# Leaving out four rows of products of ones between the rank products of a conditioned two-layer kernel

## The chip, the cores and the metric

The kernel runs on one NeuronCore of a Trainium2 chip. The metric is the device time of one execution in microseconds (us), less is better. The core has TensorE (matrix products, with a sequencer that loads weights and streams columns), VectorE, ScalarE, GpSimd, and SyncE, which here issues most of the DMAs. The engines run their own lists of instructions in order and wait for each other through semaphores.

## The reference, cut to what matters

`x` is (2, 1024, 256). The first layer makes low-rank weights out of the conditioning vector, folds them into two base matrices, and applies those:

```python
c = layernorm(cond) * gamma + beta
h = gelu(c @ W1 + bias1)
w = h @ W2 + bias2
a1, b1, a2, b2 = split(w)            # each (B, 256, 8)
u = einsum('btd,bdr->btr', x, a2)
mid = gelu(x @ base_down + einsum('btr,blr->btl', u, b2))
v = einsum('blr,btl->btr', b1, mid)
x = x + x + mid @ base_up.T + einsum('bkr,btr->btk', a1, v)
```

The second layer is a mixture of experts: a gate takes the mean of x over thirds of the rows, modulated by `mod = silu(cond) @ time_w + time_b`, chooses 2 of 4 experts (256 to 1024 to 256, tanh gelu) for each of the 2 batch elements, and adds their weighted results and that of a shared expert to x.

## The kernel before

x is held transposed, in 4 blocks of 512 rows (`BLOCKS`; 2 for each batch element), each as 2 tiles of 128 channels. Products that need precision are made of three fp32r products with a high and a low part of each operand (`product`, L724 to L726). An fp32 product shows in the trace as two records, an fp32r product as one.

The order of the work on each engine is written out by hand, one function for each engine; semaphores tie them together. The stages on TensorE are:

- 15 products of a 128x128 tile of ones with itself (`spin(15)`, L731), as soon as GpSimd has set the ones. Their result, `SPIN_PS` in `up_ps`, is read by nobody.
- The cond product (L787): 4 products with the normed conditioning vector, 2 columns each, behind the load of `w1s` and `s_cnorm`. ScalarE makes gelu of it (`hcond`, L329), VectorE spreads that into `h_diag` (L478, `s_diag`).
- The rank products of stage 0. Side a (`rank_side_a`, L744) reads chunks 0 and 1 of w and gives, behind a bias row (L735, L737), what ScalarE copies to `lr_a` (L340). Side b (`rank_side_b`) has two halves that read chunks 2 and 3 of w; each also waits for `lr_a`, and ScalarE copies each to `lr_b` (L347). `fold` (L777) multiplies `lr_a` and `lr_b` for a half and a batch element, and VectorE adds the base matrix and splits the sum into `eff_hi` and `eff_lo` (L507 to L512). Between side a and side b stands the mod sum (L797 in the trace), two products of 16 columns.
- `mid_high(blk)` (L821, L822) multiplies the high part of block blk of x, which ScalarE rounds (`x_half`, L351, behind the block's load), with `eff`; `mid_low(blk)` (L830) adds the low part. Between the blocks stand the rank products and folds of stage 1.
- Then `mid_down` for 4 blocks, and from there the experts: 48 steps of an up product and, two steps later, a down product, without a break.

Between the pieces up to the first fold stand further calls of `spin`: three products of ones behind the cond product, two between the chunks of side a, two behind the mod sum, and two behind side b half 0.

SyncE issues the loads in this order: small tables, w chunks 0 and 1, base, w chunks 2 and 3, x blocks 0 and 1, then alternately chunks of the second w and blocks of x, and the experts. Up to the sixth chunk of w none of them waits for an engine; the second base load waits for the cond product (`s_hc`). ScalarE's own order in this stage is: gelu of the cond product, silu, copy of `lr_a`, the two copies of `lr_b`, rounding of x block 0, of x block 1, and then the gelus of block 0.

Of the kernel before, what the change touches and what calls it, by code (L numbers as in the profile page):

```python
# [65 lines left out]
def build(nc, xT, small, w1, aux, w2, base, experts, out):  # L66
# [7 lines left out]
    with ctx:  # L74
# [165 lines left out]
        def free_after(unit, q):  # L240
            return max(i for i, (u, _) in enumerate(VISITS) if u == unit - 2) * PAIRS + q
# [6 lines left out]
        def _(sp):  # L248
# [38 lines left out]
            for n, (unit, blk) in enumerate(VISITS):  # L287
                if unit and (unit - 1) % TOPK == TOPK - 1:
                    for k in range(KT):
                        if n == len(VISITS) - 1 and k == KT - 1:  # L290
                            for i, (_, lo, hi) in enumerate(reversed(PARTS[blk % HALVES])):
                                sp.wait_ge(s_evac, MID_TILES + n * KT + KT + i)
                                sp.dma_start(out[:, blk, k, lo:hi],
                                             x[:, blk, k, lo:hi]).then_inc(s_out, 16)
                        else:
                            sp.wait_ge(s_evac, MID_TILES + n * KT + k + 1)
                            sp.dma_start(out[:, blk, k, :], x[:, blk, k, :]).then_inc(s_out, 16)
# [20 lines left out]
        def _(act):  # L318
# [78 lines left out]
            def x1_half(blk):  # L397
                b, h = divmod(blk, HALVES)
                for k in range(KT):
                    act.wait_ge(s_evac, blk * KT + k + 1)  # L400
                    for i, (_, lo, hi) in enumerate(PARTS[h]):
                        last = a.activation(x_hi[:, blk, k, lo:hi], x[:, blk, k, lo:hi],
                                            ACT.Identity,
                                            accum_out=sums[:, 2 * h + i, k, b:b + 1])
                last.then_inc(s_xhi, 1)
# [314 lines left out]
        def _(pe):  # L720
# [8 lines left out]
            def spin(times):  # L729
                for _ in range(times):  # L730
                    mm(SPIN_PS, ones[:, :], ones[:, :], start=True, stop=True)  # L731
# [15 lines left out]
            def rank_side_a(stage, c):  # L747
                pe.wait_ge(s_w2[stage][c], 16)
                rows_sb = w2s[stage][:, c, :].rearrange("p (g n) -> p g n", n=D)
                for r in range(4 * c, 4 * c + 4):  # L750
                    for k in range(KT):
                        rank_rows(LRA_PS[stage], rows_sb, r, k, (r - 4 * c) * KT + k)
                if c == 1:
                    if stage == 0:
                        pe.wait_ge(s_auxlo, 1)
                    rank_bias(LRA_PS[stage], P + 2 * stage * D, D).then_inc(s_lra, 1)

            def rank_side_b(stage, lh):
                pe.wait_ge(s_w2[stage][2 + lh], 16)
                pe.wait_ge(s_lra_sb, stage + 1)  # L760
                if lh == 1:
                    pe.wait_ge(s_lrb_sb, KT * stage + 1)
                rows_sb = w2s[stage][:, 2 + lh, :].rearrange("p (g n) -> p g n", n=P)
                dst = LRB_PS[stage][:, lh * P:(lh + 1) * P]
                for r in range(RANK):
                    for k in range(KT):
                        rank_rows(dst, rows_sb, r, k, r * KT + k)
                rank_bias(dst, P + (2 * stage + 1) * D + lh * P, P).then_inc(s_lrb, 1)

            def fold(stage, lh, b):  # L770
                pe.wait_ge(s_lra_sb, stage + 1)
                pe.wait_ge(s_lrb_sb, KT * stage + lh + 1)
                if lh == 1:
                    pe.wait_ge(s_effrd, eff_at(stage, 0, b))
                for k in range(KT):
                    at = k * D + lh * P
                    last = mm(EFF_PS[b][:, at:at + P], lr_a[:, b, k * P:(k + 1) * P],  # L777
                              lr_b[:, lh * P:(lh + 1) * P], start=True, stop=True)
                last.then_inc(s_fold, 1)
# [7 lines left out]
                    last = mm(HC_PS[:, n * B:(n + 1) * B], w1s[:, k, n * P:(n + 1) * P],  # L787
                              cnorm[:, k, :], start=k == 0, stop=k == KT - 1)
            last.then_inc(s_hc, 1)
            spin(3)  # L790
            pe.wait_ge(s_diag, 1)
            rank_side_a(0, 0)
            spin(2)
            rank_side_a(0, 1)
            pe.wait_ge(s_modprod, 1)
            for k in range(KT):
                last = mm(MOD_PS, ones[:, :], mod_prod[:, :, k, :], start=k == 0, stop=k == KT - 1)  # L797
            last.then_inc(s_modps, 1)
            spin(2)
            rank_side_b(0, 0)  # L800
            spin(2)
            fold(0, 0, 0)
            rank_side_b(0, 1)
            fold(0, 0, 1)
# [182 lines left out]
```

## Time and profile before

| | us |
|---|---|
| median of 3 runs | 316.27 (316.23 to 316.31) |
| profiled execution, time | 316.27 |
| profiled execution, span from first to last instruction | 314.5 |
| TensorE busy | 309.5 |
| VectorE busy | 139.7 |
| ScalarE busy | 171.5 |

Times in the rows are us from the start of the span, in one profiled execution. A merged row gives the start of its first record and the stretch to the end of its last. TensorE's products are pipelined: a record's end overlaps the start of the next, so how long a group holds the queue is read as the distance between starts. In the page, a digit is a fortieth of the span in tenths; the clock that was granted to TensorE is shown in tenths of its full level. In the rows of short stretches that number is a mean over the stretch, 1.00 for the higher of the two levels and 0.50 for the lower.

### The profile page before, as it was taken

To read this page: it belongs to the slowest core of one execution; us is meant where nothing else is said; L and a number is where in the kernel's file an instruction comes from. 1 tells how busy PE (TensorE), PEld (TensorE's weight loads), DVE (VectorE), ACT (ScalarE), POOL (GpSimd) and SP (SyncE) were. 2 spreads that over 40 slices of the span, in tenths; PEclk is the share of its full clock that TensorE was granted. 3 is DMA by queue.
4 is the path that set the end of the run, shared out by engine and by line. 5 is a ranking of instruction groups with operands and counts; after the bars stand their busy time and mean duration, and the time that the engine had idled before them with its cause. 6 is when DMAs were issued, how large, how long until landed. Compare 5 with 4: busy or idle time off the path is not lost.

```text
span 314.5 us, 3938 instructions
## 1 busy us (share of the span) xinstructions
PE 309.5 (98%) x1546; PEld 254.5 (81%) x1546; DVE 139.7 (44%) x218; ACT 171.5 (55%) x284; POOL 1.4 (0%) x22
## 2 busy tenths in 40 slices
PE   8999999999999999999999999999999999999995
PEld 8776888888888888888888888888888888888884
DVE  2375798847455415337142554143381323322332
ACT  3537698863656544575635665454755354453630
POOL 1000000000000000000000000000000000000000
PEclk9999999999999999999999999999999999999999
DMA  7999500004322400042200224010010000000101
GB/s 282 414 413 418 224 3 0 2 0 147 120 69 67 133 2 0 3 130 70 67 0 0 70 67 134 2 67 0 0 69 0 0 2 0 1 0 2 67 0 67
DMA packets 6514, 24.46 MB, mean 78 GB/s; under 512 B 728, under 2 KB 984, under 8 KB 5472
## 3 DMA queue, kind: packets, MB, share of 16 engines
q1 hardware_dynamic: 6336, 23.92, 20.8%
q10 hardware_dynamic: 160, 0.30, 0.3%
q8 instruction: 12, 0.20, 0.3%
q14 instruction: 6, 0.05, 0.1%
HBM read 22.12 MB, written 2.10 MB: 77 GB/s over the span
## 4 chain that ended last, share of the span: by engine, by line
PE 97%; ACT 1%; DVE 0%; issue 0%; DVEq 0%; POOL 0%; POOLq 0%
PE down_ps L724 15%; PE down_ps L726 15%; PE down_ps L725 15%; PE up_ps L724 14%; PE up_ps L726 14%; PE up_ps L725 14%; PE up_ps L731 3%; PE down_ps L744 2%; PE up_ps L821 1%; PE up_ps L822 1%; PE up_ps L830 1%; PE down_ps L777 1%; ACT x_hi L351 1%; PE down_ps L735 1%; ACT mid_hi L361 0%; PE up_ps L787 0%
## 5 line engine op out<-in xcount | busy, mean ns | idle before, releaser
L690 DVE TENSOR_TENSOR h_lo<-act_out,h_hi 128x1024 fp32r<-128x1024 f32 x48 | 58.8, 1225 | 146.5 <-ACT act_out L373 146.5
L372 ACT ACTIVATE h_hi<-up_ps,bias_sel 128x512 fp32r<-128x512 f32 x64 | 44.2, 690 | 81.6 <-PE up_ps L726 81.3
L724 PE MATMUL up_ps<-x_hi,wa_lo 128*128 128x512 f32 x128 | 49.9, 390 | 0.0
L726 PE MATMUL up_ps<-x_lo,wa_hi 128*128 128x512 f32 x128 | 49.8, 389 | 0.0
L725 PE MATMUL up_ps<-x_hi,wa_hi 128*128 128x512 f32 x128 | 49.8, 389 | 0.0
L726 PE MATMUL down_ps<-h_lo,wa_hi 128*128 128x512 f32 x128 | 49.8, 389 | 0.0
L724 PE MATMUL down_ps<-h_hi,wa_lo 128*128 128x512 f32 x128 | 49.8, 389 | 0.0
L725 PE MATMUL down_ps<-h_hi,wa_hi 128*128 128x512 f32 x128 | 49.8, 389 | 0.0
L373 ACT ACTIVATE act_out<-up_ps,bias_sel 128x512 f32<-128x512 f32 x64 | 43.7, 682 | 0.0
L372 ACT ACTIVATE h_hi<-up_ps,par 128x512 fp32r<-128x512 f32 x32 | 22.0, 689 | 30.4 <-PE up_ps L726 30.2
L725 PEld LDWEIGHTS down_ps<-h_hi,wa_hi 128*128 128x128 f32 x128 | 24.0, 188 | 5.0
L726 PEld LDWEIGHTS up_ps<-x_lo,wa_hi 128*128 128x128 f32 x128 | 24.0, 188 | 5.0
L726 PEld LDWEIGHTS down_ps<-h_lo,wa_hi 128*128 128x128 f32 x128 | 24.0, 188 | 5.0
L724 PEld LDWEIGHTS up_ps<-x_hi,wa_lo 128*128 128x128 f32 x128 | 24.1, 188 | 4.9
L725 PEld LDWEIGHTS up_ps<-x_hi,wa_hi 128*128 128x128 f32 x128 | 24.0, 188 | 5.0
L724 PEld LDWEIGHTS down_ps<-h_hi,wa_lo 128*128 128x128 f32 x128 | 24.0, 188 | 4.9
L724 PE MATMUL up_ps<-x_hi,wb_lo 128*128 128x512 f32 x64 | 24.9, 389 | 0.0
L725 PE MATMUL up_ps<-x_hi,wb_hi 128*128 128x512 f32 x64 | 24.9, 389 | 0.0
L726 PE MATMUL up_ps<-x_lo,wb_hi 128*128 128x512 f32 x64 | 24.9, 389 | 0.0
L724 PE MATMUL down_ps<-h_hi,wb_lo 128*128 128x512 f32 x64 | 24.9, 389 | 0.0
L725 PE MATMUL down_ps<-h_hi,wb_hi 128*128 128x512 f32 x64 | 24.9, 389 | 0.0
L726 PE MATMUL down_ps<-h_lo,wb_hi 128*128 128x512 f32 x64 | 24.9, 389 | 0.0
(131 smaller groups left out, 343.3 us busy)
## 6 DMA issues: line engine op xcount, KB each, us to landing
landing<-experts SPq DMA_DIRECT2D x20, 512.0 KB, 4.1
w<-w SPq DMA_DIRECT2D x8, 1024.0 KB, 14.5
x<-xT SPq DMA_DIRECT2D x4, 512.0 KB, 16.3
yT<-x SPq DMA_DIRECT2D x7, 256.0 KB, 2.0
par<-small SPq DMA_DIRECT2D x1, 313.0 KB, 4.1
w1s<-w ACTq DMA_DIRECT2D x1, 256.0 KB, 4.3
base_w<-base SPq DMA_DIRECT2D x1, 256.0 KB, 8.3
w1s<-base SPq DMA_DIRECT2D x1, 256.0 KB, 20.2
```

The source lines that it names most:

```text
L351: a.activation(x_hi[:, blk, :, :], x[:, blk, :, :], ACT.Identity).then_inc(s_xhi, 1)
L372: a.activation(h_hi[:, g % RING, j, :], src, ACT.Gelu_apprx_tanh, **bias(j))
L373: a.activation(act_out[:, pair % 2, j, :], src, ACT.Gelu_apprx_tanh, **bias(j)).then_inc(s_gelu, 1)
L690: v.tensor_tensor(h_lo[:, g % RING, :, :], act_out[:, g % 2, :, :], h_hi[:, g % RING, :, :].bitcast(fp32), ALU.subtract).then_inc(s_split, 1)
L724: mm(dst, w_lo, v_hi, start=start, stop=False)
L725: mm(dst, w_hi, v_hi, start=False, stop=False)
L726: return mm(dst, w_hi, v_lo, start=False, stop=stop)
L731: mm(SPIN_PS, ones[:, :], ones[:, :], start=True, stop=True)
L735: mm(dst, aux_hi[:, 0:P], aux_hi[:, at:at + n], start=False, stop=False, skip_group_check=True)
L744: return mm(dst[quad:quad + 32, :], h_diag[:, at:at + 32], rows_sb[:, part, :], start=r < 4 and k == 0, stop=False, skip_group_check=True)
L777: last = mm(EFF_PS[b][:, at:at + P], lr_a[:, b, k * P:(k + 1) * P], lr_b[:, lh * P:(lh + 1) * P], start=True, stop=True)
L821: mm(dst, eff_lo[0][:, b, k, n], x_hi[:, blk, k, :], start=k == 0, stop=False)
```

## The change

Four calls of `spin` are taken out of TensorE's list, 9 products of ones in all. The first row of 15, the definition of `spin`, all waits and everything on the other engines stay as they are.

```diff
             last.then_inc(s_hc, 1)
-            spin(3)
             pe.wait_ge(s_diag, 1)
             rank_side_a(0, 0)
-            spin(2)
             rank_side_a(0, 1)
             pe.wait_ge(s_modprod, 1)
             for k in range(KT):
                 last = mm(MOD_PS, ones[:, :], mod_prod[:, :, k, :], start=k == 0, stop=k == KT - 1)
             last.then_inc(s_modps, 1)
-            spin(2)
             rank_side_b(0, 0)
-            spin(2)
             fold(0, 0, 0)
             rank_side_b(0, 1)
             fold(0, 0, 1)
```

On TensorE, from the first row of ones to the end of the mod sum, the two programs differ so (a number behind x counts products; `w_0` is stage 0's w; four lines fewer in the file turn L797 into L795 and, further down, L821 into L817):

```order
 L731 MATMUL up_ps<-ones 128x128 x15
 L787 MATMUL up_ps<-cnorm,w1s 128x2 x4
-L731 MATMUL up_ps<-ones 128x128 x3
-L744 MATMUL down_ps<-w_0,h_diag 32x256 x8
-L731 MATMUL up_ps<-ones 128x128 x2
-L744 MATMUL down_ps<-w_0,h_diag 32x256 x8
+L744 MATMUL down_ps<-w_0,h_diag 32x256 x16
 L735 MATMUL down_ps<-aux_hi 128x256
 L737 MATMUL down_ps<-aux_lo,aux_hi 128x256
```

The two chunks of side a now stand directly behind each other and behind the cond product. In the rows that follow, up to the first fold:

```order
-L797 MATMUL up_ps<-mod_prod,ones 128x16 x2
-L731 MATMUL up_ps<-ones 128x128 x2
+L795 MATMUL up_ps<-mod_prod,ones 128x16 x2
 L744 MATMUL down_ps<-w_0,h_diag 32x128 x16
 L735 MATMUL down_ps<-aux_hi 128x128
 L737 MATMUL down_ps<-aux_lo,aux_hi 128x128
-L731 MATMUL up_ps<-ones 128x128 x2
 L777 MATMUL down_ps<-lr_b,lr_a 128x128 x2
```

Side b half 0 now follows the mod sum directly, and the first fold follows side b half 0. Nothing has changed places otherwise, and VectorE's, ScalarE's and SyncE's lists are the same as before.

## Rows read from the trace of the kernel before

**Rows 1.** The page, parts 1 and 2: busy time by engine; TensorE's granted clock.

```profile
PE 309.5 (98%) x1546; PEld 254.5 (81%) x1546; DVE 139.7 (44%) x218; ACT 171.5 (55%) x284; POOL 1.4 (0%) x22
...
PEclk9999999999999999999999999999999999999999
```

**Rows 2.** The view of waits, TensorE, whole span: line, releaser, total, times, longest.

```profile
PE up_ps L731 <- POOL ones L302: 1.0, 1, 1.0
PE up_ps L821 <- ACT x_hi L351: 0.5, 2, 0.2
```

**Rows 3.** The timeline of TensorE, 0 to 24 us: start, duration, line, tiles, count.

```profile
0.99 6.11 PE L731 MATMUL up_ps<-ones 128*128 128x128 f32 x30 [0.99 <-POOL ones L302]
7.10 1.02 PE L787 MATMUL up_ps<-cnorm,w1s 128*128 128x2 f32 x8
7.98 0.91 PE L731 MATMUL up_ps<-ones 128*128 128x128 f32 x6
8.86 1.09 PE L744 MATMUL down_ps<-w,h_diag 128*32 128x256 f32 x16
9.88 0.71 PE L731 MATMUL up_ps<-ones 128*128 128x128 f32 x4
...
12.44 0.69 PE L731 MATMUL up_ps<-ones 128*128 128x128 f32 x4
13.06 1.12 PE L744 MATMUL down_ps<-w,h_diag 128*32 128x128 f32 x32
...
14.47 0.71 PE L731 MATMUL up_ps<-ones 128*128 128x128 f32 x4
15.02 0.66 PE L777 MATMUL down_ps<-lr_b,lr_a 128*128 128x128 f32 x4
15.62 1.12 PE L744 MATMUL down_ps<-w,h_diag 128*32 128x128 f32 x32
...
18.41 0.50 PE L821 MATMUL up_ps<-x_hi,eff_lo 128*128 128x512 f32 x1 [0.21 <-ACT x_hi L351]
...
20.59 0.39 PE L821 MATMUL up_ps<-x_hi,eff_lo 128*128 128x512 f32 x1
```

**Rows 4.** The timeline of ScalarE, 0 to 24 us.

```profile
12.08 0.84 ACT L340 ACTIVATE lr_a<-down_ps,par 128x256 f32<-128x256 f32 x2 [0.69 <-PE down_ps L737]
14.58 0.28 ACT L347 ACTIVATE lr_b<-down_ps 128x128 f32<-128x128 f32 x1 [1.66 <-PE down_ps L737]
17.13 0.28 ACT L347 ACTIVATE lr_b<-down_ps 128x128 f32<-128x128 f32 x1 [2.27 <-PE down_ps L737]
17.31 1.05 ACT L351 ACTIVATE x_hi<-x 128x1024 fp32r<-128x1024 f32 x1
19.22 1.06 ACT L351 ACTIVATE x_hi<-x 128x1024 fp32r<-128x1024 f32 x1 [0.87 <-DMA x<-xT]
```

**Rows 5.** The timeline of VectorE, 0 to 24 us.

```profile
8.61 0.20 DVE L478 COPY h_diag<-hcond 128x32 f32<-128x32 f32 x1 [1.66 <-ACT hcond L329]
```

**Rows 6.** The timeline of SyncE's DMA issues, third and fourth chunk of w.

```profile
2.72 0.99 SPq L252 DMA_DIRECT2D w<-w  x2
...
3.25 0.47 SPq L252 DMA_DIRECT2D w<-w  x1
```

**Rows 7.** The view of DMA issues, same two: KB each, us to landing.

```profile
w<-w SPq DMA_DIRECT2D x1, 1024.0 KB, 10.2
...
w<-w SPq DMA_DIRECT2D x1, 1024.0 KB, 12.1
```

**Rows 8.** TensorE in short stretches: length, busy, records, granted clock, DMA.

```profile
5.50:6.00 0.50, 0.50 (x4) 1.00 1.08 459
6.00:6.50 0.50, 0.50 (x6) 1.00 0.93 393
...
313.00:314.50 1.50, 0.00 (x0) 0.00 (x0) 0.00 (x0) 0.00 (x0) 0.00 (x0) 0.65 0.13 40
```

**Rows 9.** The timeline of TensorE, its last product.

```profile
310.53 0.39 PE L726 MATMUL down_ps<-h_lo,wa_hi 128*128 128x512 f32 x1
```

## The prediction

> **What bounds the kernel now.** I read the page's shares first. TensorE is busy 309.5 of 314.5 us [rows 1]: the kernel ends when TensorE has got through its list. The view of waits for TensorE's idle time says how little is left: 1.0 us before the first product of ones, and 0.5 us in two waits for x_hi [rows 2]. The last product starts at 310.53 and takes 0.39, so it ends at 310.92 [rows 9]; the 3.6 us behind it are the last result and its store. From the first x_hi product at 18.41 on [rows 3] there is no hole but one wait of 0.2 us, so whatever starts that product earlier or later moves the end by as much, unless a transfer or another engine stops it later. So the question is only what happens between 7 and about 20.6 us, and the reader should see in rows 3 that "busy" there is partly filler.
>
> The filler is 9 products of ones, each shown as two records: 3 at 7.98, 2 at 9.88, 2 at 12.44, 2 at 14.47. Around them stand the cond product (7.10), rank side a, whose first half starts at 8.86, the mod sum, rank side b half 0 (13.06), the first fold (15.02) and side b half 1 (15.62) [rows 3].
>
> **The change, part by part.** It removes 9 instructions (18 records), whose rows read 0.91 + 0.71 + 0.69 + 0.71 = 3.02 us; the ends of products overlap the next, so by the starts of the next rows they hold the queue 0.88 + 0.64 + 0.62 + 0.55 = 2.69 us (8.86 less 7.98, and so on; the second row of rank side a starts at 9.88 + 0.64 = 10.52 in the same way). Nothing is added or moved, no wait and no DMA. If all of it were on the path the end would come 2.69 us earlier; the work is to find what else stood ready.
>
> *Row of 3.* Behind it rank side a needs h_diag. VectorE makes it at 8.61 for 0.20, ready at 8.81, after ScalarE's gelu, after the cond product [rows 5]. Side a started at 8.86 with the filler. That is 0.05 behind h_diag, about what a release takes elsewhere here (x_hi is done at 17.31 + 1.06 = 18.37, and TensorE starts at 18.41 [rows 3, 4]). Worth: 0.00 to 0.05, taken as 0; TensorE simply idles 0.7 us.
>
> *Row of 2 between the chunks.* The second half of side a can start 0.64 earlier. ScalarE's copy to lr_a then starts near 11.45 instead of 12.08 and ends near 12.3 instead of 12.9 [rows 4]. But the next consumer, side b half 0, also needs the third chunk of w. It was issued at 2.72 and took 10.2 us to land: 12.92 [rows 6, 7]. So the gain of 0.64 stops there.
>
> *Row of 2 behind the mod sum.* Side b half 0 starts at 13.06 now; at best at 12.92 plus 0.05, 12.97. These two rows together are worth 0.09, the other 1.17 us turn into TensorE's wait for the transfer: it gets to the end of the mod sum at 12.44 less 0.64, 11.80, and waits there to 12.97.
>
> *Row of 2 behind side b half 0.* lr_b is copied by ScalarE at 14.58, for 0.28 [rows 4]; moved by 0.09 it ends at 14.77. The fold can start at about 14.81 instead of 15.02: a gain of 0.21, 0.09 included. The fold holds TensorE from 15.02 to 15.62, 0.60, so side b half 1 could start at 15.41. Its chunk was issued at 3.25 and took 12.1: landed at 15.35 [rows 6, 7]. Just in time, so the 0.21 stands; the bound by this transfer would be 15.62 less 15.40, 0.22.
>
> *From there to the end.* lr_b half 1 moves from 17.13 to 16.92 and the first x_hi from 17.31 to 17.10 [rows 4]; its x block must be there by then (the trace shows no wait of ScalarE for it, but the second block's does show). The first x_hi product moves from 18.41 to 18.20. The second block of x is the last gate: ScalarE waited for its transfer and rounded it from 19.22 for 1.06, ready at 20.28 [rows 4], and that does not move, since no DMA issue hangs on the removed rows. The first product that needs it starts at 20.59 now [rows 3], so at most 20.59 less 20.32, 0.27 us, can ever pass that point. 0.21 is under it. Behind it, VectorE and ScalarE are fed by TensorE and shift with it.
>
> **Sum.** The profiled execution has a span of 314.5 us and a time of 316.27, so 1.8 lies outside the span, and 316.27 is also the median of the runs. 316.27 - 0.21 = 316.06. Bounds of this sum, as long as TensorE's clock holds: 0 (every release 0.2 later than I read it) and 0.27: 316.0 to 316.27.
>
> **The clock.** The products of ones compute nothing that is used (their tile is read by nobody), so what they do is keep TensorE at work. The page prints 9 for the granted clock in all slices [rows 1], but the rows of products show two speeds: the first 15 of ones take 6.11 us, 407 ns each, the folds' 2 products take 0.60, 300 each with their start, and the row of 3 takes 0.88, 293 each with its start [rows 3]. [...] At the other end the granted clock falls within the last 1.5 us (0.65 mean), between 2.1 and 3.6 us after the last product [rows 8, 9]. With the change TensorE idles 0.7 us from about 8.1, 1.1 from 11.8, 0.4 from 14.4, and a few tenths around 18: about 2.4 us out of 11, and what stands between the holes is small work, products of 2 columns among it [rows 3]. No hole is as long as the one at the end before which the clock fell. That is for the clock holding; that it took over 5 us of unbroken work to win it, and that nothing in this trace shows it held over a stretch with holes, is against.
>
> [...]
>
> **Rivals.**
> A, *the clock falls* (the slower side). The place is side b of stage 0, behind the wait for the third chunk. At the lower level a product of ones took 407 ns against about 220 in the middle of a row at the higher one; I take twice for the products. If the level is low while side b half 0 and the first fold run: side b half 0 up to its lr_b copy takes 1.52 now (13.06 to 14.58) and about 2.3 then, an estimate in which the products double and the releases don't: copy at 15.27, fold from 15.6 for about 0.95, side b half 1 at 16.5 instead of 15.62. All behind it is 0.9 later: 317.2. If the low stretch lies wholly between side a's second half and 12.92 it costs next to nothing, as the transfer ends at 12.92 anyway: 316.1 to 316.3. If it lasts as long as the low stretch at the start, over 5 us, the second half and the first x_hi products are slow too: 2.5 us, 318.8. It can be measured from the point where more than about 0.84 us of doubling stands behind 12.97, since 0.84 less the gain of 0.21 is 0.63.
>
> B, *the transfers bind earlier than I read*. If the third and fourth chunk are usable only at 13.06 and 15.62, nothing is gained: 316.27. For it: all transfers of this stage run on full DMA engines and some tenths of scatter are likely. Against: TensorE has no wait for them in the rows.
>
> C, *more of the 2.69 us is real*. It needs x's second block to land earlier, and the removed products touch no transfer. It would take 0.63 us to be seen as faster, against a cap of 0.27.
>
> **How the numbers follow.** The sum: 0.42. B, between it and 316.27: 0.10. A with a cost that can be measured: 0.42; A hidden behind the transfer: 0.03. C or anything else beyond the cap: 0.03. Two tenths of a per cent is 0.63 us, about what a measurement of this kernel can tell from no change. Faster by over that, under 315.64: 0.03. Within it: 0.55. Slower, over 316.90: 0.42. The likeliest is the sum, 316.06, with a range of its own of 315.95 to 316.35. The range for all reaches into A up to 318.2, leaving out its long version: 315.9 to 318.2.
>
> **What would show it.** In the changed kernel: h_diag at 8.6 and side a at 8.85 as before; TensorE's waits list one of about 0.7 us there, and one of about 0.9 us that ends at about 12.97; lr_b's first copy at 14.5, the fold at 14.8, side b half 1 at 15.4, x_hi from 17.1, first x_hi product at 18.2, second block's at 20.38 or a short wait for x_hi ended at 20.3. Products of 128x512 at 389 to 400 ns from 18 on and a granted clock of 1.0 in each stretch from 7 to 20 us would show the clock held; a granted clock of 0.5 there, side b half 0 over 1.5 us long, or folds at twice 0.60 show A. The forecast is wrong if the clock falls behind 12.9, or if side b half 0 starts later than 13.1.

## The result, and the profile after

The changed kernel took 317.69 us (median of 20 executions) against 316.27 (20 of before): ratio 1.004, 95% interval 1.0021 to 1.006. It is slower, by 0.4%. The forecast was 316.06 and no change. But the median hides what happened: the 20 lie in four groups, and the median falls at the upper edge of one that holds four of them (317.34 to 317.76), between the seven quick executions and the nine slower ones.

With the repeats below there are 34 executions of the changed kernel. Each has a mean granted clock, as a share of the full level:

| mean clock | executions | us, lowest / median / highest |
|---|---|---|
| 0.998 to 1.000 | 11 | 315.70 / 316.03 / 316.29 |
| 0.993 to 0.994 | 7 | 317.34 / 317.52 / 317.76 |
| 0.987 to 0.988 | 11 | 318.29 / 318.47 / 318.60 |
| 0.982 to 0.984 | 5 | 319.51 / 319.76 / 319.93 |

The kernel before, run 113 times beside the experiments, stayed within 315.97 to 316.74 at 0.998 to 1.000. So 23 of 34 executions lost the clock for a while, and 11 kept it and were as fast as forecast.

The profiled execution happens to be of those that kept it (316.11 us, span 314.3). TensorE's timeline, in the columns of [rows 3], answers to that group line by line:

```profile
0.99 6.34 PE L731 MATMUL up_ps<-ones 128*128 128x128 f32 x30 [0.99 <-POOL ones L302]
7.17 0.95 PE L787 MATMUL up_ps<-cnorm,w1s 128*128 128x2 f32 x8
8.85 2.02 PE L744 MATMUL down_ps<-w,h_diag 128*32 128x256 f32 x32 [0.73 <-DVE h_diag L478]
...
11.23 0.62 PE L795 MATMUL up_ps<-mod_prod,ones 128*128 128x16 f32 x4
12.88 1.12 PE L744 MATMUL down_ps<-w,h_diag 128*32 128x128 f32 x32 [1.02 <-DMA w<-w]
...
14.82 0.68 PE L777 MATMUL down_ps<-lr_b,lr_a 128*128 128x128 f32 x4 [0.46 <-ACT lr_b L347]
15.43 1.12 PE L744 MATMUL down_ps<-w,h_diag 128*32 128x128 f32 x32
...
18.22 0.50 PE L817 MATMUL up_ps<-x_hi,eff_lo 128*128 128x512 f32 x1 [0.21 <-ACT x_hi L351]
...
20.41 0.39 PE L817 MATMUL up_ps<-x_hi,eff_lo 128*128 128x512 f32 x1
```

New are the three waits in brackets: 0.73 for h_diag, 1.02 for the third chunk of w, 0.46 for lr_b. The first x_hi product is at 18.22 (18.41 before), the second block's at 20.41 (20.59). The view of TensorE's waits, which had two rows before [rows 2], has five:

```profile
PE down_ps L744 <- DMA w<-w: 1.0, 1, 1.0
PE up_ps L731 <- POOL ones L302: 1.0, 1, 1.0
PE down_ps L744 <- DVE h_diag L478: 0.7, 1, 0.7
PE down_ps L777 <- ACT lr_b L347: 0.5, 1, 0.5
PE up_ps L817 <- ACT x_hi L351: 0.5, 2, 0.2
```

The page [rows 1] has 2.4 us less work for TensorE and the same full clock:

```profile
PE 307.1 (98%) x1528; PEld 252.6 (80%) x1528; DVE 139.7 (44%) x218; ACT 171.3 (55%) x284; POOL 1.4 (0%) x22
...
PEclk9999999999999999999999999999999999999999
```

A reader of this one trace would call the change a gain of 0.16 us. What made it a loss had to be caught in other executions.

### The profile page after: what moved, and what is told of

It is laid out like the page before. It is cut to its first block, busy times and chain, and to the rows that moved or that the text cites. A ratio compares the mean times of both kernels' runs of the same rounds, so it can differ in the third digit from the quotient of the medians.

```text
span 314.3 us, 3902 instructions
## 1 busy us (share of the span) xinstructions
PE 307.1 (98%) x1528; PEld 252.6 (80%) x1528; DVE 139.7 (44%) x218; ACT 171.3 (55%) x284; POOL 1.4 (0%) x22
## 4 chain that ended last, share of the span: by engine, by line
PE 93%; DMA 3%; ACT 1%; SPq 1%; issue 0%; DVE 0%; DVEq 0%
PE down_ps L726 15%; PE down_ps L724 15%; PE down_ps L725 15%; PE up_ps L724 14%; PE up_ps L726 14%; PE up_ps L725 14%; DMA w<-w 3%; PE down_ps L744 2%; PE up_ps L817 1%; PE up_ps L818 1%; PE up_ps L826 1%; PE down_ps L777 1%; ACT x_hi L351 1%; PE down_ps L735 0%; ACT mid_hi L361 0%; ACT act_out L362 0%
## 6 DMA issues: line engine op xcount, KB each, us to landing
w<-w SPq DMA_DIRECT2D x8, 1024.0 KB, 14.6
```

## The experiments

Kernels are named by the four rows of products of ones, in order: behind the cond product, between the chunks of side a, behind the mod sum, behind side b half 0. Before is 3, 2, 2, 2; the changed kernel is 0, 0, 0, 0. "Falls" are executions with a mean clock of 0.995 or less.

### One row left out at a time

```diff
             last.then_inc(s_hc, 1)
-            spin(3)
             pe.wait_ge(s_diag, 1)
```

> Only the row of 3 behind the cond product is left out; the other three rows of 2 stay. Theory 1 (the sum of idle time between 7 and 17 us decides whether the clock falls in an execution): 0.7 of 2.4 us idle is back, so at most a few of the executions fall; most at 316.3, as before. Theory 2 (the one wait ahead of side b half 0, at 12 us, decides): no execution falls, all within 316.1 to 316.8. Theory 3 (any hole can do it, the earliest as well): about as many fall as with all four left out, 13 in 20, and the slow ones at 317.3 to 319.9. On the path the row is worth 0.00 to 0.05 by all three.

0, 2, 2, 2: median 316.49, ratio 1.001 (0.9997 to 1.0022); 3 of 11 fell, and took 317.58 to 317.84. The profiled execution was one of them (317.58), the first sight of the fall. TensorE in short stretches, each line with length, busy time (records), granted clock, DMA share and GB/s:

```profile
6.00:8.00 2.00, 1.49 (x14) 1.00 1.03 434
8.00:9.00 1.00, 0.27 (x6) 0.80 0.95 403
9.00:10.00 1.00, 1.00 (x12) 0.50 1.04 414
10.00:11.00 1.00, 1.00 (x9) 0.50 1.05 444
11.00:12.00 1.00, 1.00 (x8) 0.50 1.04 442
12.00:13.00 1.00, 1.00 (x17) 1.00 0.96 401
```

The clock falls to its lower level, 0.50, within the ninth microsecond and is back at 12. The timeline shows what it was worth:

```profile
0.99 5.59 PE L731 MATMUL up_ps<-ones 128*128 128x128 f32 x30 [0.99 <-POOL ones L302]
7.10 1.02 PE L787 MATMUL up_ps<-cnorm,w1s 128*128 128x2 f32 x8 [0.52 <-DVE cnorm L471]
8.86 1.96 PE L744 MATMUL down_ps<-w,h_diag 128*32 128x256 f32 x16 [0.73 <-DVE h_diag L478]
...
14.46 1.12 PE L744 MATMUL down_ps<-w,h_diag 128*32 128x128 f32 x32
```

The first chunk of side a takes 1.96 where it took 1.09, and side b half 0 starts at 14.46 instead of 13.06, far behind its transfer. Also new: the first row of ones ended 0.52 before the cond product could start. It took 5.59 us instead of 6.11, so in this execution the products came to full speed earlier. So the length of this wait changes from one execution to the next.

```diff
             last.then_inc(s_modps, 1)
-            spin(2)
             rank_side_b(0, 0)
```

> Only the row of 2 behind the mod sum is left out, ahead of side b half 0. Theory 1 (sum of idle time): 0.5 us idle; few or none fall, 316.18 (0.09 from the path). Theory 2 (this wait decides): it is there but only half as long as with all four left out, so some executions fall, at 317.3 or more. Theory 3 (any hole): about 13 in 20 fall.

3, 2, 0, 2: 316.22, ratio 0.9997 (0.9988 to 1.0006), no falls in 11, with a wait of 0.47 us for the third chunk. Theory 2, by which this wait alone decides, does not fit: here it is there and nothing fell, and in the trace without the row behind the cond product the clock fell with no such wait at all.

```diff
             rank_side_b(0, 0)
-            spin(2)
             fold(0, 0, 0)
```

> Only the row of 2 between side b half 0 and the first fold is left out. All theories: the fold starts 0.12 earlier, at 14.90, so the executions that hold the clock take 316.15. Theory 1: none or few fall (0.3 us idle). Theory 2: none fall. Theory 3: about 13 in 20.

3, 2, 2, 0: 316.32, ratio 1.0001 (0.9992 to 1.001), no falls in 11.

```diff
             rank_side_a(0, 0)
-            spin(2)
             rank_side_a(0, 1)
```

> Only the row of 2 between the two chunks of side a is left out. The row behind the mod sum then runs from about 11.8 to 12.4, and a wait of about 0.55 us for the third chunk stands ahead of side b half 0: 316.18 where the clock holds. Theory 1: as without the row behind the mod sum, few or none fall. Theory 2: as there too, some fall. Theory 3: about 13 in 20.

3, 0, 2, 2: 316.3, ratio 1.0002 (0.9993 to 1.0011), no falls in 11. "Any hole will do" (theory 3) is refuted: three kernels with one hole each had no fall in 33. Theory 1 stood, and a fourth had to be tested: that only the first row matters.

### Which rows together

```diff
             rank_side_a(0, 0)
-            spin(2)
             rank_side_a(0, 1)
...
             last.then_inc(s_modps, 1)
-            spin(2)
             rank_side_b(0, 0)
-            spin(2)
             fold(0, 0, 0)
```

> Of the four rows only that of 3 behind the cond product is kept; the three of 2 are left out. Theory 4 (the hole behind the cond product, together with the wait ahead of it, makes the clock fall at about 8.6 us, as the trace without the row of 3 shows; the later holes matter only once it has fallen): no execution falls, 316.06 in all. Theory 5 (the holes add up, and leaving out each of the later rows did nothing because the other two filled in): some of 11 fall, at 317.3 to 318.6.

3, 0, 0, 0: 317.25, ratio 1.0034 (1.0015 to 1.0053); 7 of 12 fell, five to about 317.5, one each to 318.40 and 319.73. Theory 4 is refuted: with the first row alone in place the clock still falls, and 7 of 12 can't be told from the 23 of 34 without it.

```diff
             last.then_inc(s_modps, 1)
-            spin(2)
             rank_side_b(0, 0)
-            spin(2)
             fold(0, 0, 0)
```

> The rows behind the cond product (3) and between the chunks of side a (2) are kept; those behind the mod sum and behind side b half 0 are left out. Theory 4: no falls, 316.06. Theory 5: fewer falls than with only the row of 3, since 0.6 us of the idle time is filled; none to 3 of 11. Where the clock holds, the fold starts at 14.81 and the gain of 0.21 is there in either theory.

3, 2, 0, 0: 316.4, ratio 1.0017 (1.0005 to 1.0029); 4 of 12 fell, all to 317.5 to 317.8. Leaving out either of these two rows alone gave no fall in 11 each; leaving out both gave 4 in 12. That is as theory 5 has it, by which the holes add up; the falls were one more than it allowed for.

### The changed kernel again

All four rows are left out:

```diff
-            spin(3)
...
-            spin(2)
...
-            spin(2)
...
-            spin(2)
```

> The changed kernel once more, to have the trace of an execution in which the clock falls (13 of 20 so far took 317.3 to 319.9, with a mean clock of 0.982 to 0.994, the others 315.9 to 316.3 with 0.998 to 1.000). Theory 4: the fall comes at 8 to 9 us, as without the row of 3, and side a's 1.96 us of products take about 4; since more holes lie behind it the clock comes back later than 12.0 in those of 318.5. Theory 5: falls come also at 12 us, with side b half 0 the first to be slow.

318.39 (10 executions), ratio 1.0054 (1.0029 to 1.008), 7 fell. The profiled one took 317.52. Its stretches:

```profile
12.00:13.00 1.00, 0.13 (x4) 1.00 0.99 418
13.00:14.00 1.00, 1.00 (x33) 1.00 1.02 434
14.00:15.00 1.00, 0.54 (x3) 0.82 0.95 393
15.00:16.00 1.00, 1.00 (x8) 0.50 0.92 270
16.00:17.00 1.00, 1.00 (x21) 0.50 1.01 406
17.00:18.00 1.00, 1.00 (x20) 0.50 1.05 438
18.00:19.00 1.00, 1.00 (x8) 0.97 1.04 434
```

and its timeline from the first fold on:

```profile
14.81 1.19 PE L777 MATMUL down_ps<-lr_b,lr_a 128*128 128x128 f32 x4 [0.46 <-ACT lr_b L347]
15.94 1.96 PE L744 MATMUL down_ps<-w,h_diag 128*32 128x128 f32 x32
...
19.66 0.50 PE L817 MATMUL up_ps<-x_hi,eff_lo 128*128 128x512 f32 x1 [0.21 <-ACT x_hi L351]
```

The clock falls at about 14.6, in the hole ahead of the first `fold`, and side b half 0, right behind the wait of 1 us for the transfer, still ran at full speed. That `fold` takes 1.19 instead of 0.68 and side b half 1 1.96 instead of 1.12; the first x_hi product is 1.44 later than in the execution that kept the clock (18.22), and the time is 1.41 longer (317.52 against 316.11). All of the loss is made in those 3.4 us. Neither theory's place was met in this trace: theory 4 had 8 to 9 us, theory 5 had 12.

Further profiled executions of the same kernel asked where the longer losses lie.

> The changed kernel, one more look for the trace of an execution of 318 us or more (15 of 30 so far). If it is one: theory 6 (two falls, or one that lasts twice as long as the 3.4 us seen so far) expects the clock low for about 7 us in all, with side a (8.8 us) and side b half 0 (12.9 us) both at half speed; first x_hi product at 20.6 to 20.8. Its rival, one short fall and another loss (a transfer that lands late because of it), expects 3.4 us of low clock and a wait for a transfer of over 1 us ahead of the first x_hi product.

> The changed kernel, for a trace of 318.3 to 318.6. Theory 6: low clock for 6.8 us in all, from about 14 to 21 us, first x_hi product past 20 and its row of 512 columns at 0.43 each instead of 0.23. The rival, 3.4 us low and a further wait, is named with it above.

> For a trace of 318.3 to 318.6 of the changed kernel. Theory 6: low clock for about 6.8 us, first x_hi product past 20. Rival: 3.4 us low and a further wait.

> The changed kernel once more. By theory 6 a trace of 318.3 to 318.6 has the clock low for about 6.8 us, first x_hi product past 20; by its rival, 3.4 us low and a further wait.

The third and fourth were again short ones (317.50 and 317.43, first x_hi product at 19.65 and 19.61), the fifth kept the clock (315.70, first x_hi product at 17.95). The sixth took 319.51:

```profile
0.00:12.00 12.00, 10.02 (x76) 1.00 0.85 334
12.00:13.00 1.00, 0.22 (x8) 0.96 1.03 434
13.00:16.00 3.00, 2.54 (x35) 0.50 1.01 371
16.00:20.00 4.00, 4.00 (x41) 0.50 1.01 414
20.00:23.00 3.00, 3.00 (x12) 0.50 1.01 421
23.00:24.00 1.00, 1.00 (x6) 0.92 1.09 459
```

```profile
12.78 1.91 PE L744 MATMUL down_ps<-w,h_diag 128*32 128x128 f32 x32 [1.03 <-DMA w<-w]
...
15.76 1.19 PE L777 MATMUL down_ps<-lr_b,lr_a 128*128 128x128 f32 x4 [0.46 <-ACT lr_b L347]
16.89 1.96 PE L744 MATMUL down_ps<-w,h_diag 128*32 128x128 f32 x32
...
21.11 0.77 PE L817 MATMUL up_ps<-x_hi,eff_lo 128*128 128x512 f32 x1
21.69 0.63 PE L818 MATMUL up_ps<-x_hi,eff_hi 128*128 128x512 f32 x1
22.11 0.63 PE L817 MATMUL up_ps<-x_hi,eff_lo 128*128 128x512 f32 x1
```

Here the clock fell at about 12.9, right behind the wait for the third chunk: side b half 0 started at 12.78 and was the first to be slow, as theory 5 expected. It stayed low to about 23, through both halves of side b, the folds and the first x_hi products: these start 0.42 to 0.43 apart instead of 0.23. No trace of the largest group, 318.3 to 318.6, was had. Its mean clock of 0.988 lies between the other two, so a low stretch of middle length is likely (theory 6), but that is argued, not shown.

### Filler ahead of the cond product instead

```diff
             pe.wait_ge(s_ones, 1)
-            spin(15)
+            spin(18)
```

(on top of the changed kernel)

> As the changed kernel, but the first row has 18 products of ones instead of 15: the cond product starts at about 7.7 instead of 7.1, side a at 9.45, the wait for the third chunk shrinks from 1.0 to about 0.5 us, and the wait ahead of the cond product is gone where the clock rises early. The path from 12.95 on is the same. Theory 5 (holes add up over the stretch): clearly fewer executions fall than the 20 in 30 of the changed kernel, 2 to 5 of 11. Theory 4 (the hole behind the cond product decides): as many fall, 7 of 11.

317.41, ratio 1.0024 (1.001 to 1.0037); 8 of 12 fell, about the share of the changed kernel (23 of 34). The expectation was wrong on the path: in the profiled execution (319.62, low from 14.2 to 24.5) the row of 18 ended at 6.68, still ahead of the normed vector, so side a started at 8.64 and the wait for the third chunk was 1.03 as ever. Three products more in front of the holes shorten none of them behind the cond product, and no protection shows in these 12.

### Rows cut to fit the waits

If the holes need filling but the filler costs 0.2 us where it ends late, rows that end in time should beat both kernels.

```diff
             last.then_inc(s_modps, 1)
-            spin(2)
+            spin(1)
             rank_side_b(0, 0)
-            spin(2)
+            spin(1)
             fold(0, 0, 0)
```

> Rows of 3, 2, 1 and 1: the last two are cut to a length that ends before the transfer (12.92) and before lr_b (14.77). Every theory: side b half 0 at 12.97, the fold at 14.81, 0.21 earlier than before; all executions hold the clock since each hole is under 0.3 us: 316.06 median, none over 316.8. Against: if the two that are kept still end late, 316.2.

3, 2, 1, 1: 316.15, the kernel before beside it 316.24; ratio 0.9998 (0.999 to 1.0007), highest 316.36, no falls. It held the clock in these 11 with 7 products instead of 9 but gains nothing that can be told from noise. Its trace shows one thing that had been overlooked: side b half 0 started at 13.12 behind the copy to lr_a, which the row between the chunks makes late.

```profile
12.50 0.47 PE L731 MATMUL up_ps<-ones 128*128 128x128 f32 x2
13.12 1.12 PE L744 MATMUL down_ps<-w,h_diag 128*32 128x128 f32 x32 [0.16 <-ACT lr_a L340]
```

```diff
             rank_side_a(0, 0)
-            spin(2)
+            spin(1)
             rank_side_a(0, 1)
...
             rank_side_b(0, 0)
-            spin(2)
+            spin(1)
             fold(0, 0, 0)
```

> Rows of 3, 1, 2 and 1. lr_a is ready at about 12.65, ahead of the third chunk at 12.92; the row of 2 behind the mod sum ends at about 12.75. Where the clock holds: side b half 0 at 12.95, fold at 14.81, 316.06. By theory 7 the time near 317 comes with the idle wait or the missing row between chunks and is rarer here; by its rival it is absent or as common in both.

3, 1, 2, 1: 316.26, the kernel before 316.19; ratio 1.0 (0.9991 to 1.0009), no falls in 11. Side b half 0 was at 12.80 and the first x_hi product at 18.15 in its trace, 0.26 earlier than before, and nothing of it arrived. ScalarE's timeline and TensorE's second x block say why in this execution:

```profile
17.05 1.05 ACT L351 ACTIVATE x_hi<-x 128x1024 fp32r<-128x1024 f32 x1
19.44 1.06 ACT L351 ACTIVATE x_hi<-x 128x1024 fp32r<-128x1024 f32 x1 [1.34 <-DMA x<-xT]
```

```profile
20.56 0.50 PE L821 MATMUL up_ps<-x_hi,eff_lo 128*128 128x512 f32 x1
```

This is the cap of the prediction at work, the second block of x: here its transfer landed at 19.44 (19.22 in the trace before), and the product was at 20.56 as before (20.59). In the changed kernel's trace ScalarE rounded both blocks in one go, so the second had landed by about 18.2:

```profile
17.12 1.99 ACT L351 ACTIVATE x_hi<-x 128x1024 fp32r<-128x1024 f32 x2
```

The cap itself varies by over 1 us.

```diff
             rank_side_a(0, 0)
-            spin(2)
             rank_side_a(0, 1)
...
             last.then_inc(s_modps, 1)
-            spin(2)
+            spin(3)
             rank_side_b(0, 0)
-            spin(2)
+            spin(1)
             fold(0, 0, 0)
```

> Rows of 3, 0, 3 and 1: without the row between the chunks the copy to lr_a ends at 12.3, so side b half 0 waits for its transfer alone; the row of 3 behind the mod sum ends at about 12.65, the single product ahead of the fold at 14.7. All theories: side b half 0 at 12.95, the fold at 14.81, first x_hi product at 18.2, the clock holds in every execution: 316.06 median, 0.2 under the kernel before. If the filler still delays something: 316.2.

> The kernel with rows of 3, 0, 3 and 1 again, for the trace of an execution near 317. Theory 7 (the clock came late in these: it rose only after the cond product or side a, which the mean clock does not show, since nothing is recorded before the rise): the first row of ones takes over 6.1 us and the cond product or side a are slow, clock held from there. Its rival, a chip with something of its own in those minutes: this time 316.1 to 316.3 in most executions.

> For a trace near 317 with rows of 3, 0, 3 and 1. Theory 7 (late rise): the first row of ones over 6.1 us, cond product or side a at half speed, and 0.8 us lost by side b half 0. Rival (something behind the stage): first x_hi product at 18.2 as in the trace of 316.1, and the loss later.

> Rows of 3, 0, 3 and 1 once more. By theory 7 a trace near 317 has a late rise of the clock and 0.8 us lost by side b half 0; by its rival the first x_hi product is at 18.2 and the loss comes later.

3, 0, 3, 1: 316.97 (ratio 1.0021, 1.0013 to 1.003), and again 316.66 (1.0027, 1.0007 to 1.0046), single executions 315.94 and 316.15. Of 23 executions 10 took up to 316.44, 11 took 316.76 to 317.27 at a mean clock of 0.997 to 1.000, and 2 took 318.74 and 318.82 at 0.994, so these two fell. All four profiled ones were among the quick ones, with the first x_hi product at 18.27 and 18.32 in the first two. So what costs the 11 some 0.5 to 1.0 us over the kernel before (316.23) stays open; theory 7, a late rise of the clock, was neither seen nor excluded. The mean clock can't tell, since the traces' record of the granted clock begins only with the rise: in the four profiled ones at 5.06, 4.69, 6.61 and 4.02 us, where the distance between products of ones falls from 427 to 223 ns, and the view of stretches shows 1.00 from 0 to 3 us all the same. The slower time came back on another chip, and not in the kernel before beside it, so it goes with the kernel.

Side by side, the kernels show what goes with the falls. The waits are TensorE's behind the cond product and up to 17 us, added up in each kernel's profiled executions:

| rows | waits, us | fell |
|---|---|---|
| 3, 2, 2, 2 | 0 | 0 of 113 |
| 3, 1, 2, 1 | 0 | 0 of 11 |
| 3, 2, 1, 1 | 0.16 | 0 of 11 |
| 3, 0, 3, 1 | 0.25 | 2 of 23 |
| 3, 2, 0, 2; 3, 2, 2, 0; 3, 0, 2, 2 | 0.45 to 0.47 | 0 of 33 |
| 0, 2, 2, 2 | 0.73 | 3 of 11 |
| 3, 2, 0, 0 | 0.93 | 4 of 12 |
| 3, 0, 0, 0 | 1.29 | 7 of 12 |
| 0, 0, 0, 0 | 2.21 | 23 of 34 |
| the same behind 18 products | 2.22 | 8 of 12 |

The share that falls grows with the sum, as theories 1 and 5 have it; the two falls with 3, 0, 3, 1 are the exception, and nothing here explains them. The sum does not decide a single execution. A hint lies in the first row of ones of the six profiled executions of the changed kernel: it took 5.21 to 5.29 us in the three with the short loss, 5.52 and 6.34 in the two that kept the clock, and 6.03 in the one with the long loss. So the moment when TensorE first comes to full speed may go with what happens later. With six traces that is not shown. In the traces of the kernels whose waits add up to 0.47 at most the row took 4.96 to 6.40 us, and the clock held in all of them.

## Why the prediction was wrong

**The sum was right where the clock held.** Forecast 0.21 earlier, 316.06; the 11 executions that kept the clock have a median of 316.03. They scatter by 0.6 us, so agreement to 0.03 is in part luck. Its steps, by the profiled one (316.11): h_diag's row worth nothing (side a at 8.85, forecast 8.85); side b half 0 at 12.88 behind the transfer, forecast 12.97; the fold at 14.82 (14.81); side b half 1 at 15.43 (15.41); first x_hi product at 18.22 (18.20); second block at 20.41 (20.38). The last product starts at 310.37 against 310.53, so 0.16 of the 0.21 arrived in this trace. The copy to lr_a, which I had ahead of the transfer, was so here; it is the limit when the row between the chunks stays.

**The step that failed is the weighing of the clock.** The prediction set as an argument for holding that no hole is as long as the one before the fall at the end of the span, gave the sum and B 0.52 together against 0.42 for rival A, and so put the cost of the clock in the sum at nothing. What the runs show: the clock fell in 23 of 34 executions, and in the traces it fell behind holes of 0.5 to 1.0 us with work between them. One such execution costs 1.1 to 3.7 us over the kernel before (317.34 and 319.93 less 316.27), in two executions of three. The length of the single hole was the wrong thing to look at. The argument against, that nothing in the trace showed the clock held over a stretch with holes, was the sound one.

The traces at 317.52 and 319.51 show it: no wait over 1.03 us behind the first row of ones, and the clock at 0.50 from 15 to 18 and from 13 to 23 us.

**Rival A had the mechanism, and was too small.** Its place was side b half 0 and the first fold. In three traces the clock fell behind side b half 0, at the first `fold` (14.6 to 14.8); in one 0.1 into side b half 0 (12.9). One short low stretch was priced at 0.9 over the kernel before; measured 1.25 (317.52 against 316.27): not the first half of side b is hit but the first `fold`, 1.19 for 0.68, and the second half, 1.96 for 1.12. The long version, a low stretch of over 5 us and 318.8 by forecast, lies between two groups: 318.3 to 318.6, of which there is no trace, and 319.5 to 319.9, where the stretch was 10 us long and more x_hi products were slow. The version hidden behind the transfer, a low stretch from side a's second half to 12.92 at next to no cost, did not show. A low stretch somewhat earlier was not hidden: without the row behind the cond product, low from 8.6 to 12, side a ran past the transfer and side b half 0 started 1.4 us later than before.

**It could not be one number.** The predicted 316.06 is right for the executions that kept the clock, and the measured 317.69 is the middle of four groups, not what a typical execution takes. The range, 315.9 to 318.2, took in the median, and that is luck: of the 34 executions 17 lie inside it, 16 above and one below. I had let the clock be a matter of either or; it is a matter of how often.

**Rivals B and C.** B (no gain, 316.27) and C (more than 0.27) did not show as the median of any group. Transfers do scatter, though not the one that B names: with 3, 1, 2, 1 the late landing of the second block of x took back all of the 0.26 in the profiled execution.

## What to carry to other kernels

Filler products beside real waits can be worth more than the path they lengthen: here 9 products that cost 0.2 us guarded against a loss of 1.3 to 3.9 us (317.34 and 319.93 less 316.03) in two executions of three. Take them away one at a time and three of the four look useless; take away two of those three, and the clock is lost in a third of the executions, so test such rows in groups and over many executions, and look at each one's clock beside its time. And one profiled execution can be the lucky kind, so a trace that shows a gain is no answer to a median that shows a loss.

## What the runs showed of the hardware that was not expected

- The clock fell with TensorE busy most of the time: in the changed kernel's traces its waits behind the cond product and up to 17 us add up to 2.2 us, and none behind the first row of ones was over 1.03 us. It was low for about 3.4 us in three traces of the changed kernel and for about 10 in another, although TensorE worked almost unbroken there (busy 4.00 of 4.00 us from 16 to 20, at 0.50).
- When it first rises varies: the 15 products of ones at the start took 5.21 us in one execution of the changed kernel and 6.34 in another. Whether the clock fell varied as well, in the same kernel. In the first the trace's record of the granted clock begins 4.36 us into the span, in the second at 6.74. Ahead of those moments the middle products of the row start 427 ns apart; in the first they start 223 to 224 apart behind it.
- Products of 512 columns start 0.23 us apart at the full clock and 0.43 at the lower; a row of 32 records of side b took 1.12 and 1.96.
